# Layer-2 selective scan: input rows broadcast by DMA from a DRAM buffer, 26 of 128 output products on GpSimd, rings of 8 input rows and 4 states

**Profiler page.** One profiled execution on the slowest core, in us unless ns is written; L12 is line 12 of the kernel. 1 busy time (PEld: TensorE's weight loads), 2 busy tenths in 40 slices (PEclk: granted clock), 3 DMA queues, 4 the chain that ended last, 5 costly groups with the idle time before them and its releaser, 6 DMA issues. The chain is left out here.

```text
span 1058.4 us, 10303 instructions; the slowest of 8 cores (1054.4 to 1058.4 us)
## 1 busy us (share of the span) xinstructions
PE 634.5 (60%) x2824; PEld 341.4 (32%) x2824; DVE 710.2 (67%) x1943; ACT 490.4 (46%) x1180; POOL 242.2 (23%) x228
## 2 busy tenths in 40 slices
PE   4599488559337987888888885759872000000264
PEld 1467332128213221333333333437661000000154
DVE  4711544350587664999999974695555899999653
ACT  3344157313232557677777741434331666666012
POOL 0000000020000003777777741150000522210100
PEclk9799759769655898899999998779885555555555
DMA  9400500000000000000000000000000000000100
GB/s 265 111 1 1 156 4 1 0 1 1 1 17 13 1 1 1 1 0 1 1 1 0 1 1 1 0 0 1 1 1 1 1 1 0 1 1 0 40 1 10
DMA packets 10225, 16.89 MB, mean 16 GB/s; under 512 B 1836, under 2 KB 4408, under 8 KB 10040
## 3 DMA queue, kind: packets, MB, share of 16 engines
q1 hardware_dynamic: 10168, 16.24, 5.4%
HBM read 15.19 MB, written 0.26 MB: 15 GB/s over the span
## 5 line engine op out<-in xcount | busy, mean ns | idle before, releaser
L1401 POOL TENSOR_TENSOR L_W<-l2a_in_row,l2a_uT 128x512 f32<-128x512 f32 x128 | 164.7, 1289 | 187.1 <-ACT l2a_in_row L1365 182.2
L1585 DVE TENSOR_TENSOR_SCAN L_W<-psum,L_W 128x1024 f32<-128x1024 f32 x64 | 145.9, 2279 | 1.9 <-POOL L_W L1401 1.9
L1940 ACT ACTIVATE l3a_ring<-l3a_pre 128x32 f32<-128x32 f32 x512 | 106.1, 233 | 49.8 <-DVE l3a_pre L1989 49.8
L1989 DVE TENSOR_TENSOR_SCAN l3a_pre<-psum,l3a_ring 128x64 f32<-128x64 f32 x512 | 120.7, 277 | 5.1 <-POOL l3a_ring L1950 0.8
L1263 PE MATMUL psum<-l2a_products,ident 128*128 128x512 f32 x256 | 122.0, 600 | 0.0
L1365 ACT ACTIVATE l2a_in_row<-psum 128x512 f32<-128x512 f32 x128 | 76.5, 597 | 61.3 <-PE psum L1197 61.0
L1197 PE MATMUL psum<-l2a_grouped,l2a_three_hot 96*128 96x512 bf16 x256 | 79.8, 394 | 39.2 <-DVE l2a_products L1594 35.8
L1926 PE MATMUL psum<-turned,l3a_xr 128*128 128x128 f32 x8 | 2.1, 441 | 158.1 <-DVE l3a_xr L2001 158.1
L1373 ACT ACTIVATE psum<-l2a_deltaT,side_by_side 128x511 f32<-128x511 f32 x128 | 88.0, 687 | 0.2
L1594 DVE TENSOR_TENSOR l2a_products<-L_W,psum 128x1024 f32<-128x1024 f32 x64 | 76.3, 1192 | 1.2 <-issue 0.8
L1263 PEld LDWEIGHTS psum<-l2a_products,ident 128*128 128x128 f32 x256 | 49.2, 193 | 40.7 <-issue 32.1
(11 more groups left out here) (539 smaller groups left out, 1273.7 us busy)
## 6 DMA issues: line engine op xcount, KB each, us to landing
side_by_side<-in_side_by_side_dram SPq DMA_DIRECT2D x1, 2321.0 KB
L_W<-in_L_ffn_W_dram SPq DMA_DIRECT2D x1, 2048.0 KB
L_W<-in_L_ffn_wi_dram SPq DMA_DIRECT2D x1, 2048.0 KB, 11.3
l0a_wmod<-in_L_wmod_dram SPq DMA_DIRECT2D x4, 384.0 KB, 10.4
l3b_mask<-_ffn_attention_mask_dram SPq DMA_DIRECT2D x1, 1024.0 KB, 6.4
l2a_grouped<-l2a_parts SPq DMA_DIRECT2D x12, 64.0 KB, 2.0
turned<-in_turned_dram SPq DMA_DIRECT2D x1, 512.0 KB, 8.4
X<-in_L_attn_x_dram SPq DMA_DIRECT2D x1, 256.0 KB, 6.0
```

Of the source, the lines that this page charges most:

```text
L1401: nc.gpsimd.tensor_tensor(inputs[:, n % OUTS, :], in_row[:, n % ROWS_IN, :], uT[:, :], ALU.mult).then_inc(input_ready, 1)
L1585: nc.vector.tensor_tensor_scan(state[p % 3].rearrange(both), decay[:, rows, :].rearrange(both), inputs[:, rows, :].rearrange(both), 0.0, A ...
L1940: nc.scalar.activation(ring[:, (t + 1) % RING, own, 0], pre[:, own, 1], ACT.Tanh).then_inc(step_done[c], 1)
L1989: nc.vector.tensor_tensor_scan(pre[:, own, :].rearrange(flat), decay[:, own, :].rearrange(flat), ring[:, t % RING, own, :].rearrange(flat) ...
```

**Old kernel.**

- time before, median of 3 runs: 1060.97 us (1060.44 to 1061.06)
- profiled execution, its own time: 1060.14 us
- span of the profiled core (slowest of eight, 1054.4 to 1058.4): 1058.4 us
- busy over the span: PE, DVE, ACT, POOL: 634.5, 710.2, 490.4, 242.2 us
- from 440 to 620 us, in each 60 us: PE, DVE, ACT, POOL busy: 50.0, 60.0, 42.7, 46.8 us; TensorE clock granted 1.00
- first and last scan of layer 2 start at: 413.9 and 623.9 us
- last read-out starts at: 628.1 us
- DMA in the first fortieth of the span (weights), all cores alike: 265 GB/s, engines 90% or more busy
- DMA from 370 to 640 us: at most 2 GB/s
- store of 256 KB from SBUF to DRAM, issue to landing: 2.3 us
- wait of VectorE for input rows (scan, for GpSimd): 1.9 us
- idle before the final sum (for TensorE): 4.3 us

**Computes.**

```python
    xn = rms(x, ssm_norm_w)
    xp = xn @ Wx
    dr, Bs, Cs = (xp[..., :R], xp[..., R:R + N], xp[..., R + N:])
    sel = jax.nn.sigmoid((xn @ Wsel + bsel) * sel_gate)
    xn = xn * sel
    imp = jax.nn.sigmoid(xn @ Wimp + bimp)
    delta = jax.nn.softplus(dr @ Wdt + bdt)
    A = -jnp.exp(A_log)
    gate = jax.nn.sigmoid(xn @ Wg + bg)
    xn = xn * gate
    Bs = Bs * imp
    Cs = Cs * imp

    def step(h, inputs):
        dt, bt, ct, xt = inputs
        dA = jnp.exp(dt[:, :, None] * A)
        h = dA * h + dt[:, :, None] * bt[:, None, :] * xt[:, :, None]
        y = jnp.sum(h * ct[:, None, :], axis=-1)
        return (h, y)
    h0 = jnp.zeros((B, D, N), x.dtype)
    seq = (delta.transpose(1, 0, 2), Bs.transpose(1, 0, 2), Cs.transpose(1, 0, 2), xn.transpose(1, 0, 2))
    _, ys = jax.lax.scan(step, h0, seq)
    y = ys.transpose(1, 0, 2)
    ssm_out = (y + x * Dp) @ Wout
```

**Modification.** B and C, once gated, are stored to a DRAM buffer of 2x128x512 floats. For every pair SyncE issues a load that broadcasts the two rows of B to all 128 partitions of a ring of 4 such loads; TensorE's spreading of B and ScalarE's copies are gone, and only C is still split in three bf16 parts (VectorE waits for the stores before it overwrites C). The ring of input products has 8 rows instead of 4, the ring of states 4 instead of 3. In the 26 pairs of `SHARED` (p % 5 is 1 or 3) VectorE and TensorE handle only the first row of the pair's output products; the second is made by GpSimd, from a row of C that another DMA broadcasts into a ring of 3. GpSimd does it two pairs after the inputs of that pair. The diff leaves out the new counters and most of the unchanged lines.

```diff
@@ layer2_mixer @@
 OUTS, GROUP = 4, 32
 PAIRS = N // 2
-SUMMED, ROWS_IN = 4, 4
+SUMMED, STATES, LOADS_IN, ROWS_OUT, INPUTS = 4, 4, 4, 3, 8
+SHARED = [p for p in range(PAIRS) if p % 5 in (1, 3)]
...
-    state = [spent[0][:, 2 * i:2 * i + 2, :] for i in range(3)]
+    state = [spent[0][:, 2 * i:2 * i + 2, :] for i in range(STATES)]
-    parts = sb("parts", [P, PARTS, 2, T], BF16)
-    grouped = sb("grouped", [PARTS * GROUP, N // GROUP, 2, T], BF16)
+    parts = sb("parts", [P, PARTS, T], BF16)
+    grouped = sb("grouped", [PARTS * GROUP, N // GROUP, T], BF16)
-    in_row = sb("in_row", [P, ROWS_IN, T])
-    inputs = spent[1][:, OUTS:2 * OUTS, :]
+    in_row, out_row = sb("in_row", [P, LOADS_IN, 2, T]), sb("out_row", [P, ROWS_OUT, T])
+    inputs = spent[1]
+    row_store = nc.dram_tensor("l2a_row_store", (2, N, T), F32, kind="Internal").ap()
     decay = m.psum[:, 0:OUTS, :]
-    out_rows, in_bank, total = m.psum[:, 4:6, :], m.bank[6], m.bank[7]
+    out_rows, att_bank, total = m.psum[:, 4:6, :], m.bank[6], m.bank[7]
...
             pe.wait_ge(scan_inputs, 1)
-            def spread(n, to, which):
+            def spread(n, to):
                 return nc.tensor.matmul(to, bc(three_hot[0:PARTS * GROUP, n % GROUP:n % GROUP + 1], [PARTS * GROUP, P]),
-                                        grouped[:, n // GROUP, which, :], start=True, stop=True)
-            def spread_in(n):
-                if n:
-                    pe.wait_ge(in_copied, n)
-                spread(n, in_bank[:, :], 0).then_inc(in_spread, 1)
+                                        grouped[:, n // GROUP, :], start=True, stop=True)
...
-                if u == TILES:
-                    pe.wait_ge(rows_grouped, 16 * PARTS * N // GROUP)
-                    spread_in(0)
-                if u == TILES + 2:
-                    spread_in(1)
...
                 if p:
                     pe.wait_ge(read, p)
-                for i in range(2):
-                    spread(2 * p + i, out_rows[:, i, :], 1).then_inc(out_spread, 1)
+                for i in range(1 if p in SHARED else 2):
+                    ins = spread(2 * p + i, out_rows[:, i, :])
+                ins.then_inc(out_spread, 1)
             def add(p):
                 pe.wait_ge(read, p + 1)
+                if p in SHARED:
+                    pe.wait_ge(pool_read, SHARED.index(p) + 1)
                 for i in range(2):
                     ins = nc.tensor.matmul(total[:, :], m.ident[:, :], products[:, p % SUMMED, i, :],
                                            start=(p == 0 and i == 0), stop=(p == PAIRS - 1 and i == 1))
                 ins.then_inc(summed, 1)
             behind = SUMMED - 2
-            spread_in(2)
-            spread_in(3)
+            pe.wait_ge(rows_grouped, 16 * PARTS * N // GROUP)
             pe.wait_ge(pv_copied, KV)
             spread_out(0)
             pe.wait_ge(heads_ready, KV)
             for p in range(PAIRS + behind):
-                if p + 2 < PAIRS:
-                    spread_in(2 * p + 4)
                 if 1 <= p < PAIRS:
                     spread_out(p)
-                if p + 2 < PAIRS:
-                    spread_in(2 * p + 5)
                 if p == PAIRS:
-                    pe.wait_ge(in_copied, N)
                     for j in range(NT):
-                        ins = nc.tensor.transpose(in_bank[:, j * P:(j + 1) * P], att[:, j, :], m.ident[:, :])
+                        ins = nc.tensor.transpose(att_bank[:, j * P:(j + 1) * P], att[:, j, :], m.ident[:, :])
                     ins.then_inc(att_turned, 1)
                 if p >= behind:
                     add(p - behind)
...
+            act.wait_ge(top_ready, TILES)
+            act.wait_ge(exps_ready, TILES)
+            nc.scalar.activation(decay[:, :, 0], m.ones[:, 0:OUTS], ACT.Copy, scale=0.0)
             for n in range(N):
-                act.wait_ge(in_spread, n + 1)
-                if n >= ROWS_IN:
-                    act.wait_ge(input_ready, n - ROWS_IN + 1)
-                nc.scalar.activation(in_row[:, n % ROWS_IN, :], in_bank[:, :], ACT.Copy).then_inc(in_copied, 1)
-                if n == 0:
-                    act.wait_ge(top_ready, TILES)
-                    act.wait_ge(exps_ready, TILES)
-                    nc.scalar.activation(decay[:, :, 0], m.ones[:, 0:OUTS], ACT.Copy, scale=0.0)
                 if n >= OUTS:
                     act.wait_ge(scanned, (n - OUTS) // 2 + 1)
                 nc.scalar.activation(decay[:, n % OUTS, 1:T], deltaT[:, 1:T], ACT.Exp, scale=w['L2_A'][:, n:n + 1]).then_inc(decay_ready, 1)
             act.wait_ge(att_turned, 1)
-            nc.scalar.activation(attT[:, :], in_bank[:, :], ACT.Copy).then_inc(attT_ready, 1)
+            nc.scalar.activation(attT[:, :], att_bank[:, :], ACT.Copy).then_inc(attT_ready, 1)
...
             pool.wait_ge(scan_inputs, 1)
-            for n in range(N):
-                pool.wait_ge(in_copied, n + 1)
-                if n >= OUTS:
-                    pool.wait_ge(scanned, (n - OUTS) // 2 + 1)
-                nc.gpsimd.tensor_tensor(inputs[:, n % OUTS, :], in_row[:, n % ROWS_IN, :], uT[:, :], ALU.mult).then_inc(input_ready, 1)
+            for p in range(PAIRS + 2):
+                if p < PAIRS:
+                    pool.wait_ge(in_loaded[p % LOADS_IN], 16 * (p // LOADS_IN + 1))
+                    if 2 * p >= INPUTS:
+                        pool.wait_ge(scanned, p - INPUTS // 2 + 1)
+                    for n in (2 * p, 2 * p + 1):
+                        nc.gpsimd.tensor_tensor(inputs[:, n % INPUTS, :], in_row[:, p % LOADS_IN, n % 2, :], uT[:, :], ALU.mult)\
+                            .then_inc(input_ready, 1)
+                q = p - 2
+                if q in SHARED:
+                    k = SHARED.index(q)
+                    pool.wait_ge(scanned, q + 1)
+                    pool.wait_ge(out_loaded[k % ROWS_OUT], 16 * (k // ROWS_OUT + 1))
+                    if q >= SUMMED:
+                        pool.wait_ge(summed, q - SUMMED + 1)
+                    nc.gpsimd.tensor_tensor(products[:, q % SUMMED, 1, :], state[q % STATES][:, 1, :], out_row[:, k % ROWS_OUT, :],
+                                            ALU.mult).then_inc(pool_read, 1)
         @block.sync
         def _(sp):
+            for i, (rows, count) in enumerate(((BT, 1), (CT, 2))):
+                sp.wait_ge(rows_gated, count)
+                sp.dma_start(row_store[i], rows[:, :]).then_inc(rows_stored, 16)
             sp.wait_ge(rows_split, 1)
             for g in range(N // GROUP):
                 for k in range(PARTS):
-                    sp.dma_start(grouped[k * GROUP:(k + 1) * GROUP, g, :, :], parts[g * GROUP:(g + 1) * GROUP, k, :, :])\
+                    sp.dma_start(grouped[k * GROUP:(k + 1) * GROUP, g, :], parts[g * GROUP:(g + 1) * GROUP, k, :])\
                         .then_inc(rows_grouped, 16)
+            sp.wait_ge(rows_stored, 32)
+            for p in range(PAIRS):
+                if p >= LOADS_IN:
+                    sp.wait_ge(input_ready, 2 * (p - LOADS_IN) + 2)
+                sp.dma_start(in_row[:, p % LOADS_IN, :, :], row_store[0, 2 * p:2 * p + 2, :].partition_broadcast(P))\
+                    .then_inc(in_loaded[p % LOADS_IN], 16)
+                if p in SHARED:
+                    k = SHARED.index(p)
+                    if k >= ROWS_OUT:
+                        sp.wait_ge(pool_read, k - ROWS_OUT + 1)
+                    sp.dma_start(out_row[:, k % ROWS_OUT, :], row_store[1, 2 * p + 1, :].partition_broadcast(P))\
+                        .then_inc(out_loaded[k % ROWS_OUT], 16)
         @block.vector
         def _(dve):
...
-            nc.vector.tensor_tensor(BT[:, :], BT[:, :], imp, ALU.mult)
-            nc.vector.tensor_tensor(CT[:, :], CT[:, :], imp, ALU.mult)
+            nc.vector.tensor_tensor(BT[:, :], BT[:, :], imp, ALU.mult).then_inc(rows_gated, 1)
+            nc.vector.tensor_tensor(CT[:, :], CT[:, :], imp, ALU.mult).then_inc(rows_gated, 1)
             dve.drain()
             for k in range(PARTS):
-                nc.vector.tensor_copy(parts[:, k, :, :], BC[:, :, :])
+                nc.vector.tensor_copy(parts[:, k, :], CT[:, :])
                 dve.drain()
+                if k == 0:
+                    dve.wait_ge(rows_stored, 32)
                 if k < PARTS - 1:
-                    nc.vector.tensor_tensor(BC[:, :, :], BC[:, :, :], parts[:, k, :, :], ALU.subtract)
+                    nc.vector.tensor_tensor(CT[:, :], CT[:, :], parts[:, k, :], ALU.subtract)
                     dve.drain()
             dve.sem_inc(rows_split, 1)
...
                 rows = slice(2 * p % OUTS, 2 * p % OUTS + 2)
                 dve.wait_ge(input_ready, 2 * p + 2)
                 dve.wait_ge(decay_ready, 2 * p + 2)
-                if p >= 3:
-                    dve.wait_ge(read, p - 2)
-                nc.vector.tensor_tensor_scan(state[p % 3].rearrange(both), decay[:, rows, :].rearrange(both),
```

(22 more changed lines are left out.)

**Effect.** The edit saved 1.6% of the run time.

The changed kernel takes 1045.11 us (median of four runs, 1043.57 to 1045.62) against 1061.01 us of the kernel before: ratio 0.9844, 95% interval 0.9814 to 0.9873, 15.9 us less. The profiled execution took 1043.57 us, its slowest core 1041.7 us. Times in this document leave out slow executions, which every kernel has now and then: the cores of one die show a lower granted clock and the time is 1.5% or more longer.

A forecast was written before the change was run, and what follows sets the result against it. VectorE, alternating scans and read-outs almost without waits, was taken as the bound, with GpSimd becoming as long. Terms: -13.1 (half read-outs) - 1.9 (waits) + 2 (GpSimd's lead used up) = -13 us, giving 1048 us, range 1043 to 1059.

The forecast's parts named there:

- The size of a half read-out: VectorE's scan loop: 26 of 64 pairs read out one row, 689 ns instead of 1192, saving 13.1 us in all.
- The waits on input rows: VectorE in the scan loop: GpSimd fills its ring during attention, which removes VectorE's waits of 1.9 us.
- The work before attention: Before attention: splitting C alone is shorter by about 2 us, but VectorE waits for two stores; taken as even.
- GpSimd as a second bound: Scan loop, per five pairs: twelve GpSimd products take 16.0 us against VectorE's 15.5; lead used up late, 2 us given back.
- The DMA: Broadcast loads: 40 MB in about 200 us, near 200 GB/s, fit at some 70% of 284 GB/s, four loads ahead.
- The prediction's other side: Broadcast loads reach only about 150 GB/s, every scan waits, time ends near 1115 us; slower outcomes overall 0.12.

**Why the prediction was right, and where two of its terms were off.**

**Main cause.** VectorE sets the pace of the layer-2 scan, and it is relieved of 26 of 128 output products: each shared pair takes 2.78 us instead of 3.31. From the first to the last scan start the time fell from 210.0 to 194.2 us on the core that was slowest before; 25 x 0.53 = 13.2 us of it are narrower read-outs and 2.6 us are waits that vanished (1.7 us on five of the eight cores). With all products back on VectorE and the rest of the change kept, that distance was 207.5 us and the kernel took 1058.2 us.

**The size of a half read-out: right.** The prediction took 1192 ns for a full one and 689 ns for a half one, from another line of the same shape, 0.50 us per pair, 13.1 us in all. Measured are 663 ns and 0.53 us of pitch, 13.2 us for the 25 that lie between the first and the last scan.

**The waits on input rows: right.** The prediction took off the 1.9 us that the profile names. On that core 0.2 us of them lie before the first scan, and 0.5 us more are a wait of a read-out for TensorE; in all the loop gave up 2.6 us, of which 0.4 us has no named wait.

**The work before attention: taken as even, and even for the scan.** From its first split to the instruction behind the last one VectorE took 4.94 us before (307.52 to 312.46) and 3.69 us after (308.35 to 312.04), 0.65 us of which were the wait for the stores. The 1.25 us did not reach the scan: over the eight cores the first scan starts at 413.5 us in the mean before and at 413.6 us after.

**GpSimd as a second bound: the term that failed.** The prediction charged 1.33 us per product, read from two products in 2.66 us, got 16.0 us of GpSimd against 15.5 us of VectorE per five pairs, and gave 2 us back, a figure that it did not work out: 0.5 us in each of some 13 groups is 6 us, of which GpSimd's lead would cover a part. But those two had not run freely: before the change GpSimd was fed one input row at a time through TensorE and ScalarE. It stood idle for ScalarE before each burst, and inside the burst it waited again. ScalarE's copy of the second row in the kernel before:

```profile
502.37 0.60 ACT L1365 ACTIVATE l2a_in_row<-psum 128x512 f32<-128x512 f32 x1 [0.20 <-PE psum L1197]
```

The copy ends at 502.97 us. The two products run from 501.67 to 504.33 us and one lasts 1.28 us, so the second started at about 503.05 us, right behind the copy, and not at 502.91 us, 1.24 us after the first. Back to back a product costs 1.24 us (six in 7.46), twelve cost 14.9 us, and nothing was given back. With 32 products and no further loads of C rows GpSimd ran gapless at five in 6.19 us, and 191.0 us lay between first and last scan. The rule "take the pitch of the engine from a stretch in which nothing feeds it late" would have given -15 us instead of -13; the measured change is -15.9 us. The rest, about 1 us, fits the part behind the last scan start, which got 1.3 us shorter in the mean of the cores and for which the prediction had no term.

**The DMA: the right side, with less room than it said.** The prediction put the queue at some 70% of 284 GB/s, a rate taken from the other transfers of the kernel. With 26 products the loads asked for about 203 GB/s (3072 KB per 15.5 us) and did not hold anything up: the 512 KB loads landed after 4.0 to 6.4 us, by core, and about 9.3 us were there. With 32 products they asked for 1280 KB per 6.09 us, 215 GB/s, and got 187 to 216 GB/s in stretches of 40 us; landing took 8.5 to 10.2 us, and GpSimd waited 4.0 to 8.4 us per core for its rows. The loop then lasted 195.0 to 199.4 us, against 194.2 us with 26 products, and the kernel 1051.8 us, against 1047.7 us for 26 products and a ring of 4 on the same chip. The loss was not GpSimd's own: without the loads of C rows all waits went. So for this load pattern the loads begin to come late somewhere between 203 and 215 GB/s asked for per core.

What makes them late (memory, the engines, or the eight cores together) is not settled here: the DMA engines were 1.01 busy in one stretch, but 0.11 busy for 2 us while loads were on their way. The prediction's other side, that 128 reads of one row would stay at 150 GB/s, did not come true. Its 1115 us for that case is rough: 40.4 MB at 150 GB/s are 269 us, 59 us more than the loop took, which puts the time at 1120 us. The Trainium skill, HBM Reference, section Specifications (TRN2), gives about 358 GB/s as the share of each of two cores that stream together. These broadcast loads came late at 187 to 216 GB/s, far below it, so for them the measured rate decides.

**What the parts are worth.** The sharing needs the DMA path. With the input rows still spread by TensorE and copied by ScalarE, and only the products shared, the distance was 202.6 us and the time 1056.9 us: GpSimd got its rows too late, and 17 scans waited for it, 5.9 us in all. The deeper ring of input products needs no place in the explanation: with the DMA path and 4 rows instead of 8 the distance was 194.2 us as well. What the fourth state is worth was not tried.

**VectorE undisturbed by a full GpSimd.** The scan took 2278 ns (median, core 3) before and 2277 ns after, though GpSimd's busy share rose from 0.78 (46.8 of 60 us) to 0.96. On cores 4, 6 and 7 the scans show medians of 2298 to 2322 ns after, 2278 to 2282 ns before, but they start no later: the distance from first to last is 194.2 us there too. The Trainium skill, GPSIMD Engine Reference, section Specifications (the row on SBUF interfaces), says that GpSimd shares them with VectorE and contends with VectorE instructions that run in a 2-port mode or have two SBUF inputs. Scan and read-out here each have one operand in PSUM, and the pitch around a full read-out, 3.31 us before and after, agrees.

**What to carry to other kernels.**

When an engine runs without a gap and others stand idle by a quarter, move part of its work by the piece, and price the receiving engine from its back-to-back pitch, not from a stretch in which it is fed late. Then look at what feeds the new work: here the sharing alone was worth some 7 us of the loop and with the supply by DMA 15.8 us, and with six more products the loads came late before the engine was overloaded. The count at which an offload stops paying is set by the first of these to fill up, so set the landing time of the loads against the time that the ring gives them (here 10.1 us against 9.3), and don't go by busy shares alone.

**What was unexpected in the hardware.**

- Broadcasting rows of 2 or 4 KB from DRAM to 128 partitions on all eight cores ran at 188 to 208 GB/s per core with 4.0 to 6.4 us to landing (512 KB, medians by core). Asked for 215 GB/s instead of 203, it gave 187 to 216 GB/s, with 8.5 to 10.2 us to landing: 6% more demand made a load last up to two and a half times as long (4.0 to 10.1 us on core 2).
- Within that the rate swung widely: on core 2, with 32 products, 2 us stretches between 560 and 580 us ran at 43 to 330 GB/s, at DMA busy shares of 0.11 to 1.21, though loads were on their way all the time.
- A GpSimd product of 128x512 float32 shows as 1.27 to 1.29 us but follows the one before after 1.24 us: consecutive ones overlap slightly, so a sum of the durations overstates its work by some 3%.
